# One more norm block turned through HBM, the first low-rank phases in rounded parts, and a split last norm, in an attention and feed-forward layer pair

## The edit

Three things are changed.

1. Upper norm block 2 now goes through HBM as blocks 0 and 1 do: it is stored at step (MO, 11, 3), its eight loads stand on SyncE's queue after those of block 1 and one weight load, and it is transposed on VectorE at step (MO, 13, 0), where block 1 stood; block 1 moves a step ahead, to (MO, 12, 3). TensorE's transposes of block 2 at unit 5 of phase 12 go; those of block 3 stay.
2. The low-rank product of the two P2 phases is done in rounded parts too: three matmuls instead of one f32 matmul for each bank. Two more splits are listed for it (the first half of lora_B at steps (MF, 1, 0) and (MF, 1, 1)), and the split of the gated rows moves to (MF, 2, 2) and (MF, 2, 3), with part_low now ahead of turn within a step.
3. For the last of the four blocks of the final norm, ScalarE scales and stores 512 columns in place of 1024; VectorE scales the other 512 after its own 1024, and SyncE stores them.

Hunks that only change the counts of waits on the transposes' semaphores are left out below.

```diff
@@ -47,18 +47,18 @@
            (MF, 0, 3), (MF, 0, 3), (MF, 1, 0), (MF, 1, 1)]
-LT_AT = [(MO, 12, 5), (MO, 12, 11)]
-YST_AT = [(MO, 11, 0), (MO, 11, 2), None, None,
+LT_AT = [(MO, 12, 11)]
+YST_AT = [(MO, 11, 0), (MO, 11, 2), (MO, 11, 3), None,
           (MF, 1, 0), (MF, 1, 0), (MF, 1, 1), (MF, 1, 2)]
-YLD_AT = [(MO * NPH + 11) * 4 + 3, (MO * NPH + 12) * 4 + 1, None, None] + [
+YLD_AT = [(MO * NPH + 11) * 4 + s for s in (3, 5, 6)] + [None] + [
     (m * NPH + ph) * 4 + s for m, ph, s in
     ((MF, 1, 2), (MF, 1, 2), (MF, 1, 3), (MF, 2, 0))]
-TURN_AT = [(MO, 12, 2), (MO, 13, 0), None, None,
+TURN_AT = [(MO, 12, 2), (MO, 12, 3), (MO, 13, 0), None,
            (MF, 2, 0), (MF, 2, 1), (MF, 2, 2), (MF, 2, 3)]
...
           (MF, 4, 8), (MF, 4, 11), (MF, 5, 5), (MF, 5, 8)]
-PART_HI_AT = [(MF, 5, 0), (MF, 6, 1), (MF, 10, 1), (MF, 12, 1)]
-PART_LO_AT = [(MF, 5, 1), (MF, 6, 2), (MF, 10, 2), (MF, 12, 2)]
+PART_HI_AT = [(MF, 1, 0), (MF, 2, 2), (MF, 6, 1), (MF, 10, 1), (MF, 12, 1)]
+PART_LO_AT = [(MF, 1, 1), (MF, 2, 3), (MF, 6, 2), (MF, 10, 2), (MF, 12, 2)]
 GT_AT = [(MF, 2, 8), (MF, 7, 11)]
@@ -195,6 +195,8 @@
         SR = sbuf("SR", NSLOT * 2048)
+        with nc.sbuf_tensor("LO_0", [128, 4 * 4096], F32) as lo_first:
+            LO_0 = lo_first
         AC = sbuf("AC", 4 * 4096)
@@ -234,6 +236,8 @@
         LB_HI, LB_LO = LO[:, 1024:2048], LO[:, 0:1024]
+        LB_HI_0 = LO_0[:, 3 * 4096 + 1024:3 * 4096 + 2048]
+        LB_LO_0 = LO_0[:, 3 * 4096:3 * 4096 + 1024]
         MID_HI, MID_LO = LO[:, 2176:2688], LO[:, 2720:3232]
@@ -391,8 +395,11 @@
                     ).then_inc(S[f"out_l{tb}"], 16)
+            sync.wait_ge(S["fin_dve"], 5)
+            sync.dma_start(out=d_out[896:1024, 1024:1536], in_=rows(zone(MF)[0], 3)[:, 2]
+                           ).then_inc(S["out_l3"], 16)
             for tb in range(4):
-                sync.wait_ge(S[f"out_l{tb}"], 16)
+                sync.wait_ge(S[f"out_l{tb}"], 32 if tb == 3 else 16)
                 sync.wait_ge(S[f"out_r{tb}"], 16)
...
@@ -655,14 +662,11 @@
                 cols = slice(q * 512, (q + 1) * 512)
-                if pi == P2:
-                    pe.wait_ge(S["gt_out"], 1)
-                    pe.wait_ge(S["lb0_ld"], 16)
-                    trio = ((MIDT[0], LB_L0),)
-                else:
-                    pe.wait_ge(S["part_lo"], {P3: 2, P7: 3, P4: 4}[pi])
-                    mh, ml, bh, bl = [a.bitcast(F32R) for a in (MID_HI, MID_LO, LB_HI, LB_LO)]
-                    trio = ((mh, bh), (mh, bl), (ml, bh))
+                pe.wait_ge(S["part_lo"], {P2: 2, P3: 3, P7: 4, P4: 5}[pi])
+                mh, ml = MID_HI.bitcast(F32R), MID_LO.bitcast(F32R)
+                bh, bl = (LB_HI_0, LB_LO_0) if pi == P2 else (LB_HI, LB_LO)
+                bh, bl = bh.bitcast(F32R), bl.bitcast(F32R)
+                trio = ((mh, bh), (mh, bl), (ml, bh))
                 for tb in banks:
@@ -690,9 +694,7 @@
                 if at in LT_AT:
-                    if u == 11:
-                        pe.wait_ge(S["lt_up"], LT_AT.index(at))
-                    to_features(2 + LT_AT.index(at), ib)
+                    to_features(3 + LT_AT.index(at), ib)
                 if at in LRA_AT:
...
@@ -857,12 +859,13 @@
                 act.wait_ge(S["fin_rs"], tb + 1)
-                r = rows(zone(MF)[0], tb)[:, 2:4]
+                r = rows(zone(MF)[0], tb)[:, 2:4] if tb < 3 else rows(zone(MF)[0], tb)[:, 3]
                 act.activation(out=r, in_=r, func=AF.Identity, bias=NMR[:, tb:tb + 1],
...
                 act.wait_ge(S["fin_act"], tb + 1)
-                act.dma_start(out=d_out[512 + tb * 128:640 + tb * 128, 1024:2048].rearrange(
-                    "p (a e) -> p a e", a=2), in_=r).then_inc(S[f"out_r{tb}"], 16)
+                to = d_out[512 + tb * 128:640 + tb * 128, 1024:2048]
+                act.dma_start(out=to.rearrange("p (a e) -> p a e", a=2) if tb < 3 else to[:, 512:1024],
+                              in_=r).then_inc(S[f"out_r{tb}"], 16)
 
...
@@ -897,17 +900,20 @@
                 if n == 0:
+                    act.wait_ge(S["lb0_ld"], 16)
+                elif n == 1:
                     act.wait_ge(S["gt_out"], 1)
-                elif n == 1:
+                    act.wait_ge(S["gt_mm"], 1)
+                elif n == 2:
                     act.wait_ge(S["lb1_ld"], 16)
-                elif n == 2:
+                elif n == 3:
                     act.wait_ge(S["gt_out"], 2)
...
                     act.wait_ge(S["lbd_ld"], 32)
-                if n != 1:
-                    act.wait_ge(S["mm"], 4 * (MF * NPH + {0: 3, 2: 9, 3: 11}[n] + 1))
-                act.copy(out=(LB_HI if n % 2 else MID_HI).bitcast(F32R),
-                         in_=(MIDT[0], LB_L1, MIDT[1], LB_D)[n]).then_inc(S["part_hi"], 1)
+                if n >= 3:
+                    act.wait_ge(S["mm"], 4 * (MF * NPH + {3: 9, 4: 11}[n] + 1))
+                act.copy(out=(LB_HI_0, MID_HI, LB_HI, MID_HI, LB_HI)[n].bitcast(F32R),
+                         in_=(LB_L0, MIDT[0], LB_L1, MIDT[1], LB_D)[n]).then_inc(S["part_hi"], 1)
 
...
@@ -1018,7 +1024,7 @@
                     if at in LT_AT:
-                        take_features(2 + LT_AT.index(at), ib)
+                        take_features(3 + LT_AT.index(at), ib)
                     if at in LRA_AT:
...
@@ -1205,7 +1211,7 @@
                 dve.drain()
-                if m == MO and i == 0 and tb >= 2:
+                if m == MO and i == 0 and tb == 3:
                     to = turned(tb).rearrange("p (k c g i) -> p k g c i", k=2, c=8, g=4)
@@ -1248,6 +1254,10 @@
                                   op0=ALU.subtract, op1=ALU.mult).then_inc(S["fin_dve"], 1)
+                if tb == 3:
+                    r = rows(z, tb)[:, 2]
+                    dve.tensor_scalar(r, r, MVT[:, 2 * c:2 * c + 1], RSTD[:, c:c + 1],
+                                      op0=ALU.subtract, op1=ALU.mult).then_inc(S["fin_dve"], 1)
 
@@ -1301,8 +1311,9 @@
                 dve.wait_ge(S["part_hi"], n + 1)
-                hi, lo = (LB_HI, LB_LO) if n % 2 else (MID_HI, MID_LO)
-                dve.tensor_sub(lo.bitcast(F32R), (MIDT[0], LB_L1, MIDT[1], LB_D)[n],
+                hi = (LB_HI_0, MID_HI, LB_HI, MID_HI, LB_HI)[n]
+                lo = (LB_LO_0, MID_LO, LB_LO, MID_LO, LB_LO)[n]
+                dve.tensor_sub(lo.bitcast(F32R), (LB_L0, MIDT[0], LB_L1, MIDT[1], LB_D)[n],
                                hi.bitcast(F32R)).then_inc(S["part_lo"], 1)
@@ -1369,14 +1380,14 @@
                     gates_out(0 if ph == 2 else 1)
+                for n in at_step(PART_LO_AT, (m, ph, s)):
+                    part_low(n)
                 for n in at_step(TURN_AT, (m, ph, s)):
...
                                       op=ALU.add).then_inc(S["la_diff"], 1)
-                for n in at_step(PART_LO_AT, (m, ph, s)):
-                    part_low(n)
             for tb in range(4):
```

More of the change, by code:

```diff
@@ L551, in _ @@
                 if m == MF and (ph, s) == (0, 0):
-                    pool.wait_ge(S["lt_mm"], 2)
-                    pool.wait_ge(S["lt_low"], 2)
+                    pool.wait_ge(S["lt_mm"], 1)
+                    pool.wait_ge(S["lt_low"], 3)
                     pool.dma_start(out=LB_L0, in_=d_lb[:, 0:1024]).then_inc(S["lb0_ld"], 16)
@@ L617, in to_features @@
             def to_features(n, ib):
-                if n == 2:
+                if n == 3:
                     pe.wait_ge(S["eye_ld"], 16)
@@ L633, in low_rank_in @@
                     pe.wait_ge(S["la_ld"], 16)
-                    pe.wait_ge(S["lt_up"], 2)
-                    pe.wait_ge(S["lt_low"], 2)
+                    pe.wait_ge(S["lt_up"], 1)
+                    pe.wait_ge(S["lt_low"], 3)
                 if n == 4:
@@ L804, in split_high @@
                     else:
-                        act.wait_ge(S["lt_up"], 2)
-                        act.wait_ge(S["lt_low"], 2)
+                        act.wait_ge(S["lt_up"], 1)
+                        act.wait_ge(S["lt_low"], 3)
                 elif pi == P2:
@@ L873, in take_features @@
             def take_features(n, ib):
-                act.wait_ge(S["lt_mm"], n - 1)
+                act.wait_ge(S["lt_mm"], n - 2)
                 act.copy(out=XR[:, 0:8192].rearrange(
@@ L882, in take_low_rank @@
                 if n == 4:
-                    act.wait_ge(S["lt_low"], 6)
+                    act.wait_ge(S["lt_low"], 7)
                 tb = n % 4
@@ L975, in _ @@
                     if m0 == MF:
-                        act.wait_ge(S["lt_mm"], 2)
-                        act.wait_ge(S["lt_low"], 2)
+                        act.wait_ge(S["lt_mm"], 1)
+                        act.wait_ge(S["lt_low"], 3)
                     src = bank(4 * q, 4)
@@ L1087, in evict @@
                     if m == MF:
-                        dve.wait_ge(S["lt_low"], 6)
+                        dve.wait_ge(S["lt_low"], 7)
                     add(z[2], z[0]).then_inc(S["ev_dve"], 1)
```

## The computation

```python
# x: (8192, 2048) f32; 16 heads of 128
# attention among the heads of each token
q, k, v = x @ Wq.T, x @ Wk.T, x @ Wv.T          # (B, S, 16, 128)
scores = jnp.einsum('bshd,bsgd->bshg', q, k) / math.sqrt(128)
out = jnp.einsum('bshg,bsgd->bshd', softmax(scores), v)
x = _layernorm(x + out @ Wo.T)                   # no scale, no shift, eps 1e-5
# feed-forward: base matrix, and 8 gated low-rank experts of rank 16, top 2
result = x @ base_w.T + base_b
probs = softmax(x @ router_w.T + router_b)       # the two largest, made to sum to 1
mid = jnp.einsum('nd,edr->ner', x, lora_A) * gate[:, :, None]
lora_out = jnp.einsum('ner,erd->nd', mid, lora_B)
x = _layernorm(x + result + 2.0 * lora_out)
```

## Baseline

| | before |
|---|---|
| time, median of 3 | 1647.53 us (lowest 1646.98) |
| profiled execution | 1647.79 us |
| its span, slowest core | 1646.2 us (cores 1643.6 to 1646.2) |
| granted TensorE clock | 0.998 to 0.999 on every core |
| PE busy | 1634.2 us, 99% of the span |
| DVE, ACT, POOL busy | 981.6, 590.3, 222.4 us |
| DMA traffic | 344.54 MB, mean 209 GB/s |
| chain that ended last | PE 98%, DMA 1% |

### Profiler output for the unedited kernel

One profiled execution on the slowest core, in us unless ns is written; L12 is line 12 of the kernel. 1 busy time (PEld: TensorE's weight loads), 2 busy tenths in 40 slices (PEclk: granted clock), 3 DMA queues, 4 the chain that ended last, 5 costly groups with the idle time before them and its releaser, 6 DMA issues.

```text
span 1646.2 us, 22834 instructions; the slowest of 8 cores (1643.6 to 1646.2 us)
## 1 busy us (share of the span) xinstructions
PE 1634.2 (99%) x8396; PEld 1352.5 (82%) x8396; DVE 981.6 (60%) x1021; ACT 590.3 (36%) x647; POOL 222.4 (14%) x289
## 2 busy tenths in 40 slices
PE   9999999999999999999999999999999999999998
PEld 6888888888888887878888888888888887888886
DVE  3376555455656545657775442676776556568675
ACT  3233322233333224443344436333333232233232
POOL 0021212002121310020111100121210001111210
PEclk9999999999999999999999999999999999999999
DMA  9686899637789988796679755789899397586993
GB/s 278 200 222 146 233 252 288 183 95 173 192 207 239 287 254 267 237 284 172 179 188 251 228 168 141 185 239 228 202 268 234 94 228 189 155 191 179 233 274 106
DMA packets 111277, 344.54 MB, mean 209 GB/s; under 512 B 10272, under 2 KB 32816, under 8 KB 108352
## 3 DMA queue, kind: packets, MB, share of 16 engines
q0 software_dynamic: 42240, 173.18, 46.1%
q1 hardware_dynamic: 59344, 142.63, 27.5%
q10 hardware_dynamic: 9584, 27.27, 5.2%
HBM read 280.12 MB, written 60.82 MB: 207 GB/s over the span
## 4 chain that ended last, share of the span: by engine, by line
PE 98%; DMA 1%; ACT 0%; DVE 0%; issue 0%; SPq 0%; DVEq 0%; ACTq 0%
PE PS L588 92%; PE PS L641 2%; PE PS L611 2%; PE PS L668 1%; DMA WR<-wq 1%; PE PS L600 1%; PE PS L722 0%; PE PS L623 0%; ACT AC L861 0%; PE PS L649 0%; ACT SR L818 0%; SPq L345 0%; DVE AC L1237 0%; DVE GS L1240 0%; ACT GS L857 0%
## 5 line engine op out<-in xcount | busy, mean ns | idle before, releaser
L588 PE MATMUL PS<-WH,SR 128*128 128x512 f32 x4008 | 923.8, 391 | 0.0
L588 PEld LDWEIGHTS PS<-WH,SR 128*128 128x128 f32 x4008 | 749.1, 188 | 155.8 <-issue 1.3
L1066 DVE TENSOR_TENSOR WH<-WR,WH 128x1024 fp32r<-128x1024 f32 x278 | 340.1, 1223 | 604.8 <-ACT WH L792 604.5
L792 ACT CAST WH<-WR 128x1024 fp32r<-128x1024 f32 x278 | 293.0, 1054 | 928.5 <-PE PS L588 875.8
L588 PE MATMUL PS<-SR,WH 128*128 128x512 f32 x2640 | 598.8, 389 | 0.0
L588 PEld LDWEIGHTS PS<-SR,WH 128*128 128x128 f32 x2640 | 495.4, 188 | 103.2 <-issue 0.4
L1147 DVE TENSOR_TENSOR SR<-XR,SR 128x1024 fp32r<-128x1024 f32 x199 | 240.4, 1219 | 13.0 <-ACT SR L818 13.0
L818 ACT CAST SR<-XR 128x1024 fp32r<-128x1024 f32 x199 | 206.2, 1050 | 22.1 <-DVE XR L1132 19.0
L1079 DVE TENSOR_TENSOR AC<-AC,PS 128x2048 f32<-128x2048 f32 x69 | 155.7, 2281 | 0.0
L418 POOL DMA_DIRECT2D WR<-wv x32 | 27.5, 859 | 216.0 <-DMA WR<-wv 142.0
L418 POOL DMA_DIRECT2D WR<-bw x32 | 30.0, 975 | 194.9 <-DMA WR<-bw 136.0
(11 more groups left out here) (135 smaller groups left out, 515.4 us busy)
## 6 DMA issues: line engine op xcount, KB each, us to landing
t<-WR POOLq DMA_DIRECT2D x40, 512.0 KB, 5.7
WR<-t SPq DMA_DIRECT2D x40, 512.0 KB, 8.7
WR<-wk SPq DMA_DIRECT2D x40, 512.0 KB, 5.0
WR<-wv SPq DMA_DIRECT2D x40, 512.0 KB, 5.8
WR<-wo SPq DMA_DIRECT2D x40, 512.0 KB, 4.7
WR<-bw SPq DMA_DIRECT2D x40, 512.0 KB, 8.7
WR<-wq SPq DMA_DIRECT2D x39, 512.0 KB, 7.3
WR<-wq POOLq DMA_DIRECT2D x32, 512.0 KB, 7.5
```

Of the source, the lines that this page charges most:

```text
L588: inst = pe.matmul(out, stat, mov, start=(first and c == 0 and n == 0), stop=(last and c == 1 and n == 2))
L792: act.copy(out=wslot(w, 0).bitcast(F32R), in_=raw(w)).then_inc(S["w_hi"], 1)
L1066: dve.tensor_sub(wslot(w, 1).bitcast(F32R), raw(w), wslot(w, 0).bitcast(F32R)).then_inc(S["w_lo"], 1)
```

## Expected

TensorE was taken to bound the kernel where the change acts. Gains of 3.4 us less a stall of about 4 us: 1647.5 - 3.4 + 4 is 1648.1 us; predicted 1648 us, range 1643.8 to 1655.

## On the chip

Change in run time: +0.79%.

| | before | after |
|---|---|---|
| time, median | 1647.53 us | 1660.91 us |
| ratio to before, 95% interval | | 1.0079 (1.0061 to 1.0097) |
| profiled execution | 1647.79 us | 1660.91 us |
| its span, slowest core | 1646.2 us | 1659.3 us |
| granted TensorE clock | 0.998 to 0.999 | 0.994 to 0.996 |

The change made the kernel 0.8% slower, by 13.4 us.

The account below looks back on a forecast made before the run.

Parts of the forecast that it names:

- the stall of about 4 us: TensorE around 1255 to 1275 us: block 2's late landing holds VectorE's next weight split; about 4 us, eating the gain.
- 8 us of full DMA engines: Between 1210 and 1265 us: 2 MB more traffic at some 250 GB/s, 8 us, against a few microseconds of slack.
- the strongest way to the slower side: Third block lands so late that VectorE holds two steps: some 12 us of stall, 1656 us, still within 2%.
- the gain of 0.4 us: Kernel end: the last ScalarE pass of 1.24 us halves, VectorE scales more, same bytes stored; about 0.4 us saved.
- The slack: Summed weights last issued at 1253.84 us, ScalarE on a step's weights from 1262.58 without DMA waits: a few microseconds.
- The rival: Around 1255 to 1275 us: added traffic also delays the summed weights; counted within the 4 us stall, no chance of its own.
- The three gains: Norm block transposes about 1.7 us, low-rank products in two P2 phases 1.3, last norm about 0.4; together 3.4 us.

## Looking back

### Why the forecast of 1648 us was wrong

The forecast had the place of the stall, and it had the mechanism in the main: a late block holds VectorE, and VectorE holds TensorE. It was wrong in the size of one term, the stall, and it left out the clock. It gave 1648 us with a range up to 1655 us; the kernel took 1660.91 us, 1.0079 times the kernel before (1.0061 to 1.0097).

**The main cause.** Sending a third 128-row block through HBM makes VectorE wait for that block's loads at a fixed place in its order, ahead of a weight split that TensorE needs. On the slowest core the block's last load was issued at 1257.5 us and took 19.4 us to land, VectorE's transposes began at 1277.0 us, and TensorE went on at 1280.9 us. It had stood still for 12.3 us in three pieces. With the store and the loads of that one block left out, and every compute instruction kept, the kernel took 1.0003 times the time of the kernel before (0.9993 to 1.0014). With all transfers kept and only the wait for that block's loads taken away, it took 1.0015 times that time, against 1.0075 with the wait in an otherwise like kernel: the wait alone is worth some 10 us, and at least 5 by the ends of the two intervals.

**The step that failed: the stall of about 4 us.** It measured 12.3 us. The forecast had set it against a round figure of 8 us of full DMA engines less some slack. That is a count of bytes, and the cost was a matter of one landing time. The forecast had the loads start at 1250 us or later, after the block's store had landed; they began at 1251.3 us, though the store had landed at 1248.7 and it was the queue, busy with the loads ahead, that set the start. What it did not do was to carry the sum on: eight loads are issued one after another by one queue, which took 6.2 us here, and the last landed 19.4 us after its issue, where block 1's loads before the change had landed after 8.1 to 10.8 us (slowest core). Then come 2.5 us of transposes and 1.4 us until TensorE runs. Without stalls TensorE would have wanted those weights at about 1265 us (three steps of 5.44 us after 1248.8 us); it got them 15.8 us later. The case that the forecast named as the strongest way to the slower side, VectorE holding two steps for some 12 us of stall, came near to it in size; in fact VectorE held three steps, the first two for blocks 0 and 1, which took this way before the change too and whose loads now landed later. With 12.3 us in place of 4 the forecast's own sum gives 1656.4 us, already outside its range; the slower matmuls (3.6 us) and the gain of 0.4 us that did not come make it 1660.4.

**The slack was read from one core.** The forecast said that ScalarE worked on its weights without waiting for DMA so far. That holds on the core that it read. On six of the eight cores of the kernel before, ScalarE already stood 4.7 to 5.5 us for a summed weight in this stretch, and TensorE lost nothing, as the weight still came in time. That much less slack was left for a third block.

**The clock was not priced.** TensorE had stood still for 6.62 us when it went on at 1267.85 us. The granted clock was 0.50, the lower level of 1.2 GHz, in the stage of 1265 to 1270 us, and that step of 24 matmuls took 8.35 us instead of 5.70. Over the kernel the costliest group of matmuls took 927.4 us instead of 923.8: 3.6 us. The Trainium skill, page "TensorE: Matmul & The Clock Gate", section "What's actually happening", says that the throttled state is the default and that "activity releases the throttle". The trace agrees: the clock fell behind a wait in a kernel that ran at 1.00 in this stretch before the change, and once the matmuls went on it stood at 0.66 in the next stage of 5 us and at 1.00 in the one after.

**The rival: late weights behind fuller DMA engines.** This is real, and the smaller part. With all transfers kept, nobody waiting for the third block's loads, and block 1's transposes in their old step, the kernel took 1.0015 times the time before (1.0004 to 1.0026). ScalarE waited up to 9.5 us for summed weights there, yet TensorE lost only 0.9 to 2.4 us in the profiled execution, the fastest one. Since the gains of some 3 us are in this kernel too, the traffic and what hangs on it cost some 5.5 us (an estimate: 1650.0 less 1644.5), beside the some 10 us of the wait. The changed kernel's own trace gives like parts: on core 7 ScalarE began on the last late weight at 1268.2 us, from where it takes 2.6 us until TensorE can run (1.15 to the split, 1.44 more), so by the weight alone TensorE could have gone on at about 1270.8 us, 5.7 us late; the other 10.1 us came from VectorE, its wait for the third block and the transposes behind it. The forecast had treated the two as one term.

**Are the three stalls three costs?** No. The change had also moved the transposes of block 1, the block ahead of the third one (block 2), one step earlier. With them put back to their old step, a stall of 5.6 us vanished on one core, and the time stayed at 1.0075 (1.0057 to 1.0093); TensorE restarted there at 1278.34 us instead of 1278.22. With block 2's transposes moved one step later as well, two executions took 1652.4 and 1652.8 us. What counts is the distance between the last landing and the step that has to wait for it.

**The three gains.** The rounded parts in the first two low-rank phases gave the 1.3 us that were forecast: 25.3 us of matmuls fell to 24.0. With the two smaller parts of the change alone the median fell by 1.4 us, ratio 0.9992 (0.9982 to 1.0002). The transposes that went from TensorE are put at about 1.7 us, from the trace before; no run separates them. The split of the last norm was forecast at 0.4 us and gave nothing that can be seen: ScalarE's pass fell from 1.24 to 0.81 us, but VectorE's extra pass ended later, its store was the last to leave, and from the last matmul to the end of the span it was 8.3 us with the split and 8.15 us without (each on its slowest core).

**Left open.** Why the kernel without the third block's transfers showed none of the 3 us of gains is explained only in part: stalls of 0.5 to 2.5 us were left on seven of its cores, in the earlier step of block 1's transposes. Why the third block's loads took 19.4 us was not taken apart. They were in flight with the loads of weights by SyncE's queue and two summed weights of GpSimd's, at a DMA share of 1.0 and above. The Trainium skill, page "DMA: Bandwidth & Descriptors", section "Queues, rings and completion order", says that a DMA engine takes turns between the queues that have work for it, packet by packet. Such sharing would lengthen each transfer when queues are full; that the landing time grew from a median of 8.8 us (block 1, before) to 17.2 us (block 2, after) agrees with it, as it would with other causes, and no run here shows the turns themselves.

### What to carry to other kernels

VectorE took its work in order here, and its wait for a transfer held the split behind it. In such a kernel a round trip through memory is priced by one sum: issue of the last piece, its landing time in that stretch as loaded, the work behind it, against the moment at which the bottleneck engine wants what comes next. A count of added bytes says little about it. The slack is to be read on every core. And the stalls on TensorE cost more than their length here: behind 12.3 us of them the matmuls took 3.6 us longer.

### What had not been expected of the hardware

- With the transfers kept and block 2's loads not waited for, ScalarE stood 8.0 to 9.5 us for a summed weight on each core, and TensorE lost 0.9 to 2.4 us only; in the kernel before, ScalarE stood 4.7 to 5.5 us there on six cores and TensorE lost nothing.
- In the stretch of 1180 to 1290 us, a store of 1 MB took 20.6 to 23.0 us to land on the slowest core, whether two or three were made, while the loads of 128 KB grew: block 0's from a median of 11.9 to 15.1 us, block 1's from 8.8 to 12.6 us, and block 2's took 17.2 us.
- On core 3, an idle of 12.47 us in one piece (block 1's transposes in their old step) and pieces of 5.59 and 5.13 us with a slow step between them ended with the same span, 1658.0 us.
